# Two-layer graph network on one core: the first content of the fourth scatter table

## The diff under test

The tensor `first_dram` goes; the dense product of a block is stored into the rows of table 3 (`acc_tensors[ACCS - 1]`), which loses its fill of zeros but for its 128 spare rows. Messages with k below `OPEN` = (1 + 13 + 49 + 2) * 4 = 260, those of groups 0 to 64, go round tables 0 to 2 only; from message 260 on they go round all four, and the first of them waits until all 49 products are stored. The steps take one group each (groups 0 to 62) where they had two of every three groups (to group 94); in every third group a `support` block and a step now follow each other, and the step waits for the eviction of the block from bank 7. The stage that sums the tables loads four pieces per block instead of five, and adds three times instead of four.

```diff
@@ -57,8 +57,8 @@
     z_dram = nc.dram_tensor("z_dram", [rows, D], F32).ap()
     sup_dram = nc.dram_tensor("sup_dram", [rows, D], F32).ap()
     count_dram = nc.dram_tensor("count_dram", [P, BLOCKS * P], F32).ap()
-    first_dram = nc.dram_tensor("first_dram", [rows, D], F32).ap()
     acc_tensors = [nc.dram_tensor(f"acc{k}", [rows + P, D], F32).ap() for k in range(ACCS)]
+    first_dram = acc_tensors[ACCS - 1]
     base_dram = nc.dram_tensor("base_dram", [GROUPS], I32).ap()
     wide_dram = nc.dram_tensor("wide_dram", [GROUPS], I32).ap()
 
@@ -165,9 +165,10 @@
 
 
         lend = lender(room[:])
-        accs = lend(ROOM, (ACCS + 1) * D)
+        accs = lend(ROOM, ACCS * D)
         y0 = accs[:, :, 0:D]
         xo0 = lend(ROOM, D)
+        lend(ROOM, D)
         x1_t = lend(2, KT, P)
         z_out = lend(2, D)
         w_s = lend(KT, D)
@@ -370,11 +371,12 @@
             return (n - m + rings - 1) // rings
 
         def acc_of(k):
-            return k % ACCS
+
+            return k % (ACCS if k >= OPEN else ACCS - 1)
 
         def acc_before(k):
 
-            return k - ACCS if k >= ACCS else None
+            return next((j for j in range(k - 1, -1, -1) if acc_of(j) == acc_of(k)), None)
 
         def sup_after(g):
 
@@ -390,8 +392,9 @@
         def step_after(g):
 
 
-            j = 2 * (g // EVERY) + g % EVERY - 1
-            return j if g % EVERY and j < 1 + BATCHES + BLOCKS else None
+            return g if g < 1 + BATCHES + BLOCKS else None
+
+        OPEN = (1 + BATCHES + BLOCKS + 2) * GROUP
 
         def step_kind(j):
             if j == 0:
@@ -399,10 +402,10 @@
             t, i = (j - 1) // (KT + 1), (j - 1) % (KT + 1)
             return ("turn", t) if i == 0 else ("product", t * KT + i - 1)
 
-        def bank7_free(eng, g):
+        def bank7_free(eng, g, here=False):
 
             steps = [step_kind(step_after(i))[0] for i in range(g) if step_after(i) is not None]
-            sups = sum(sup_after(i) is not None for i in range(g))
+            sups = sum(sup_after(i) is not None for i in range(g + here))
             if sups:
                 eng.wait_ge(sup_out, EARLY + sups)
             if "degrees" in steps:
@@ -466,7 +469,8 @@
             sp.wait_ge(b0_in, 16)
             sp.dma_start(acc_tensors[1].rearrange("(b p) d -> p b d", p=P),
                          b0_rows.rearrange("p (o d) -> p o d", o=1).broadcast_to([P, BLOCKS + 1, D])).then_inc(acc_ready[1], 16)
-            for k in range(2, ACCS):
+            sp.dma_start(acc_tensors[ACCS - 1][rows:rows + P, :], zeros).then_inc(acc_ready[ACCS - 1], 16)
+            for k in range(2, ACCS - 1):
                 sp.dma_start(acc_tensors[k].rearrange("(b p) d -> p b d", p=P),
                              zeros.rearrange("p (o d) -> p o d", o=1).broadcast_to([P, BLOCKS + 1, D])).then_inc(acc_ready[k], 16)
             sp.wait_ge(flag_ready, 1)
@@ -475,7 +479,7 @@
                 sp.wait_ge(hit_added, HC)
                 sp.dma_start(count_dram, tables[:, 0:BLOCKS * P]).then_inc(count_stored, 16)
             with sp.Else():
-                sp.dma_start(first_dram.rearrange("(b p) d -> p b d", p=P),
+                sp.dma_start(first_dram[0:rows, :].rearrange("(b p) d -> p b d", p=P),
                              zeros.rearrange("p (o d) -> p o d", o=1).broadcast_to([P, BLOCKS, D])).then_inc(first_zero, 16)
             for s in range(2 * XT, BLOCKS):
                 sp.wait_ge(sup_done, s - XT + 1)
@@ -504,7 +508,6 @@
                     sp.wait_ge(n0.normed, i - ROOM + 1)
                 for k in range(ACCS):
                     sp.dma_start(accs[:, q, k * D:(k + 1) * D], acc_tensors[k][i * P:(i + 1) * P, :]).then_inc(accs_in[q], 16)
-                sp.dma_start(accs[:, q, ACCS * D:(ACCS + 1) * D], first_dram[i * P:(i + 1) * P, :]).then_inc(accs_in[q], 16)
                 if i == ROOM:
                     sp.dma_start(w_s, w_self.rearrange("(k p) n -> p k n", p=P)).then_inc(ws_in, 16)
             all_stored(sp, n0, ROOM)
@@ -545,6 +548,9 @@
                     if k % GROUP == 0:
                         pool.wait_ge(to_ready, k // GROUP + 1)
                     pool.wait_ge(msg_ready, k + 1)
+                    if k == OPEN:
+                        for q in range(2):
+                            pool.wait_ge(first_stored[q], 16 * uses(q, 2, BLOCKS))
                     if before is None:
                         pool.wait_ge(acc_ready[acc_of(k)], 32 if acc_of(k) == 0 else 16)
                     else:
@@ -1029,10 +1035,10 @@
 
             def sum_accs(i):
                 q = i % ROOM
-                dve.wait_ge(accs_in[q], 16 * (ACCS + 1) * (i // ROOM + 1))
-                for k in range(1, ACCS + 1):
+                dve.wait_ge(accs_in[q], 16 * ACCS * (i // ROOM + 1))
+                for k in range(1, ACCS):
                     ins = nc.vector.tensor_tensor(y0[:, q, :], y0[:, q, :], accs[:, q, k * D:(k + 1) * D], ALU.add)
-                    if k < ACCS:
+                    if k + 1 < ACCS:
                         then(ins)
                 ins.then_inc(n0.y_ready, 1)
 
@@ -1231,7 +1237,7 @@
                         bank7_free(pe, G)
                         support(sup_after(G))
                     if step_after(G) is not None:
-                        bank7_free(pe, G)
+                        bank7_free(pe, G, True)
                         step(step_after(G))
             with pe.Else():
                 for s in range(EARLY, BLOCKS):
```

## The program it belongs to

```python
# layer 0: weighted messages, summed at src
support = x @ W0
out = segment_sum(edge_weight[:, None] * support[dst], src, N)
x = layernorm(x + out + b0)
# layer 1: mean over in-edges, summed at dst
agg = segment_sum(x[src], dst, N)
deg = segment_sum(ones, dst, N)
rst = x @ W_self.T + (agg / maximum(deg, 1)[:, None]) @ W_neigh.T + b
x = layernorm(x + relu(rst))
```

## The kernel as it stood

| | |
|---|---|
| median of 3 runs | 2764.44 us (2762.54 to 2770.14) |
| profiled execution | 2760.58 us, span 2758.8 us |
| heavy groups | until about 194 us |
| messages (first and last indirect add issued) | 217.3 and 1521.2 us |
| loads and sums of the tables | from 1529.94 us to about 1761 us |
| gathers and layer 1 | the rest |

### One profiled run, no edit

One profiled execution on the slowest core, in us unless ns is written; L12 is line 12 of the kernel. 1 busy time (PEld: TensorE's weight loads), 2 busy tenths in 40 slices (PEclk: granted clock), 3 DMA queues, 4 the chain that ended last, 5 costly groups with the idle time before them and its releaser, 6 DMA issues. The chain is left out here.

```text
span 2758.8 us, 31881 instructions
## 1 busy us (share of the span) xinstructions
PE 2340.2 (85%) x8168; PEld 1136.1 (41%) x8168; DVE 1541.7 (56%) x4578; ACT 966.1 (35%) x1748; POOL 1780.3 (65%) x1362
## 2 busy tenths in 40 slices
PE   6658898899898888877776599878999999999997
PEld 2224444444444444443342244333444444444443
DVE  7676555554555555555553688432455555666664
ACT  1224555554555544444444244300111111222221
POOL 1006888888887888888888300165677777777772
PEclk9999999999999999999998799998999999999999
DMA  9948999999999999999999999776777777777773
GB/s 343 400 156 131 169 164 168 165 169 161 166 164 162 164 146 140 141 148 136 141 140 136 325 397 403 277 259 225 239 233 223 225 225 227 229 235 235 231 232 104
DMA packets 265883, 574.85 MB, mean 208 GB/s; under 512 B 31629, under 2 KB 31866, under 8 KB 265566
## 3 DMA queue, kind: packets, MB, share of 16 engines
q0 software_dynamic: 151424, 354.51, 68.0%
q1 hardware_dynamic: 78222, 151.08, 15.2%
q10 hardware_dynamic: 36048, 67.12, 6.8%
HBM read 301.20 MB, written 284.23 MB: 212 GB/s over the span
## 5 line engine op out<-in xcount | busy, mean ns | idle before, releaser
L553 POOL DMA_INDIRECT acc<-room x676 | 1071.8, 1586 | 438.6 <-ACT room L699 233.7
L597 POOL DMA_INDIRECT room<-z_dram,idx_all x676 | 675.3, 999 | 487.8 <-issue 423.8
L1208 PE MATMUL bank<-room 128*128 128x512 f32 x1352 | 699.2, 641 | 7.4 <-ACT room L699 7.3
L1305 PE MATMUL bank<-room,sel 128*128 128x512 f32 x1352 | 626.9, 609 | 35.2 <-ACT room L793 24.8
L699 ACT ACTIVATE room<-bank 128x512 f32<-128x512 f32 x676 | 396.9, 595 | 546.4 <-DMA acc<-room 521.0
L985 DVE SCALAR_TENSOR_TENSOR room<-agg,in_hi,room 128x512 f32<-128x512 f32 x169 | 127.2, 752 | 589.9 <-ACT room L654 588.0
L1305 PEld LDWEIGHTS bank<-room,sel 128*128 128x128 f32 x1352 | 255.9, 195 | 337.3 <-issue 299.9
L793 ACT CAST room<-sel 128x512 bf16<-128x512 f32 x169 | 104.3, 617 | 779.3 <-DVE sel L1074 776.7
L1200 PE MATMUL bank<-room 128*128 128x128 f32 x1352 | 201.6, 296 | 195.5 <-issue 180.8
L1208 PEld LDWEIGHTS bank<-room 128*128 128x128 f32 x1352 | 245.8, 204 | 196.4 <-issue 146.3
L1200 PEld LDWEIGHTS bank<-room 128*128 128x128 f32 x1352 | 180.7, 203 | 301.5 <-issue 301.2
(11 more groups left out here) (150 smaller groups left out, 2141.7 us busy)
## 6 DMA issues: line engine op xcount, KB each, us to landing
room<-acc SPq DMA_DIRECT2D x196, 256.0 KB, 5.5
acc<-agg SPq DMA_DIRECT2D x3, 12800.0 KB, 74.8
acc<-in_x ACTq DMA_DIRECT2D x1, 12544.0 KB, 66.0
first_dram<-agg ACTq DMA_DIRECT2D x49, 256.0 KB, 4.7
room<-first_dram SPq DMA_DIRECT2D x49, 256.0 KB, 6.6
x_dram<-room ACTq DMA_DIRECT2D x49, 256.0 KB, 5.4
z_dram<-room ACTq DMA_DIRECT2D x49, 256.0 KB, 5.6
room<-z_dram SPq DMA_DIRECT2D x49, 256.0 KB, 4.1
```

The source lines that it names most:

```text
L553: nc.gpsimd.indirect_dma_start(acc_tensors[acc_of(k)], bass.IndirectOffsetOnAxis(to_all[:, HC + k:HC + k + 1].bitcast(U32), axis=0), msg[: ...
L597: nc.gpsimd.indirect_dma_start(gathered[:, slot, :], None, z_dram, bass.IndirectOffsetOnAxis(idx_all[:, k:k + 1].bitcast(U32), axis=0),).t ...
L1208: nc.tensor.matmul(psum_msg[c][:], mix[:, q, c * P:(c + 1) * P], win[:, q, :], start=True, stop=True).then_inc(msg_summed, 1)
L1305: nc.tensor.matmul(psum_sum[q][:], sel[:, q, c, :], gathered[:, slots + c, :], start=c == 0, stop=c == GROUP - 1)
```

## On the chip

The kernel now needs 1.2% more time.

The kernel after takes 2798.72 us (median of 4 runs, 2791.99 to 2803.22), the kernel before 2764.93 us in the runs beside it: a ratio of 1.0118, 95% interval 1.0092 to 1.0144, or 34 us slower. The profiled execution has a span of 2798.8 us, 40.0 us more than before.

What follows compares the result with a forecast made beforehand. The prediction took POOL's indirect adds to pace the message stage and DMA to bound the table sums. 2764 + 39 for three tables - 24 for the load made 2779, put at 2776 us for shorter landings, range 2744 to 2806.

Steps and rivals of the forecast that it cites:

- the step that the forecast put first: Message stage: with three tables, landing plus restart exceeds three issues (5.55 us) and sets the pace of the first 260 messages.
- The term that was mis-sized: Message stage, first 260 messages: (5.9 + 0.3) / 3 = 2.07 us each, 0.15 us more, 39 us in all (15 to 60).
- The way to the other side: Message stage: landing falls to about 5.4 us, saved loads count in full, about 2745 us; chance of faster by over 0.3% 0.30.
- The stage that sums the tables: End of kernel, DMA-bound: one piece less per block saves 31 us, but PE becomes the limit, so 24 us.
- The fill: Before the messages: table 3's dropped fill lies under the heavy groups, whose end DVE and PE set, and gives nothing.
- The steps: Message stage: steps crowded into 63 groups lengthen PE's work, but the slower pace makes room; no time added.

## Afterwards

### Why the prediction had the side and the cause, and missed the size

**The main cause.** The kernel became slower because the first 260 messages had three tables to go round instead of four. Two adds into one table must not overlap, so a message costs at least (landing + the time until the next add starts) / tables. With three tables alone, and nothing else of the change, the first 65 groups of messages took 573.7 us instead of 503.8, and the kernel 2840.15 us instead of 2763.66. The whole change made it 581.3 us. This was the step that the forecast put first, and it holds. The adds waited for their table and not for their message: in the changed kernel 74% of the first 260 started within 1.0 us of the landing of the one before them in their table, while their messages had been ready for a median of 10.8 us. The Trainium skill ("DMA: Bandwidth & Descriptors", section "Rules for kernel authors") says that beside an accumulating DMA another access of the same bytes must wait for its semaphore. The kernel keeps to that, with one wait per table; no run here left the wait out.

**The term that was mis-sized.** The forecast took 0.15 us more per message, 39 us in all (36 in its last figure), and 77.5 us were measured, 0.30 us per message. It had taken 5.9 us for the landing and 0.30 us behind it. The 0.30 us are the idle time that the timeline prints between two adds on a busy POOL; they are not the time from a landing to the start of the add that waits for it. That time is 0.75 us at the least and 0.79 us in the median. A replay with the real landings of the kernel after, in which each add starts at the later of 1.85 us behind the add before it and the landing of its table's last add plus a fixed time, gives 536.6 us from message 0 to message 259 with 0.3 us, 568.0 us with 0.75 us, and 571.8 us with 0.8 us; measured are 577.4 us. So this step alone is worth 31 to 35 us, nearly as much as the whole forecast of the term. That the forecast's pace of 2.07 us meets the replay with 0.3 us (259 x 2.07 = 536) is luck: the mean landing was 5.70 us and not 5.9, which would give 2.00 us and 518 us, and the unevenness of the landings, which an average leaves out, made up for it.

**The way to the other side.** The forecast named shorter landings as the way in which the kernel could become faster, with landings of 5.4 us. They did become shorter: a mean of 6.04 us with four tables, 5.70 us in the kernel after with three, and 4.97 us in a run with two. The Trainium skill says in the same page, section "Latency and other measured facts", that lighter HBM load means a smaller fixed cost; the three runs agree in direction, though none of them tells HBM from the queue, or fewer adds in flight from adds that come more slowly. But 5.70 + 0.8 = 6.5 us is still well above the 5.55 us that three issues take. Slack of one issue, 1.85 us, had been worth more than it looked, because it hid the 0.8 us as well as the late landings.

**The stage that sums the tables.** The forecast said 24 us saved, with PE as the next limit. From the landing of the last message to the end the time fell by 26.3 us, and with that load and its addition taken out of the kernel before it fell by 23.7 us. PE was busy 59.15 of 60 us there afterwards, 54.4 before. This step holds in size and in reason.

**The fill.** The forecast said that the fill of the fourth table lies under the heavy groups and gives nothing, since DVE and PE set their end. This step was wrong, by 10.1 us in the other direction: the first message started at 207.2 us instead of 217.3. Before the messages come the heavy groups, a loop of PE and DVE. One of them took about 6.2 us while fills alone filled the DMA queues, at 386 to 409 GB/s, and 4.4 us without one. With a fill of the same size put back into the changed kernel the first message started at 217.3 us again, and the kernel took 2814.21 us instead of 2798.72. DVE and PE do set the end of the heavy groups, but their loop is slowed by the traffic beside it: DVE's idle time between two dependent additions was about 0.8 us during a fill and 0.2 us after it. With the fill back the time lay above the forecast's range, which ended at 2806 us: that the measured time lay inside it is in part luck, a saving that the forecast did not have beside a table term that it had too small.

**The steps.** The dense product of the heavy groups is made in steps between the messages, and the change crowds them into fewer groups. The forecast said that the slower pace makes room for them. With the crowded steps alone, and four tables, the first 65 groups took 3.2 us more, and the kernel 2772.78 us, a ratio of 1.0034 (1.001 to 1.0058). In the changed kernel PE waited 52.4 us for ACT to free the bank of the steps, where it was 22.4 us with four tables, but POOL never had to wait for it: after the first eight, the messages lay ready for 3.5 us or more before their adds. So there was room on PE and ACT, as the forecast said. The changed kernel still took 7.6 us more for the 65 groups than the kernel with three tables alone. A replay like the one above, with 0.8 us and the landings of each, gives 571.8 and 565.8 us from message 0 to message 259, where 577.4 and 569.2 were measured: 6.0 of these 8.2 us came with later landings (5.70 us in the mean, 5.65 with the tables alone). Whether the steps made them later stays open; it is a small difference between two single executions.

The sum as forecast was +36 for the tables, -24 for the load, 0 for the fill and 0 for the steps, 2776 us. As measured it was about +70 for the tables, -26 for the load, -10 for the fill and +8 for what the rest of the change added in the 65 groups, and with 0.7 us less in the last landing and 0.3 in the rest, 40 us in the profiled execution and 34 us between the medians.

### What to carry to other kernels

When dependent DMAs rotate over n targets, the price of a step is (landing + restart) / n, and it is nearly free as long as it stays under the issue time; measure the restart as the distance from a landing to the start of the instruction that waited for it, not as the idle time between instructions that did not wait. To see which of two waits held an instruction, compare when each of them ended; the releaser that the profile names can be the other one. The margin of a rotation that "waits for nothing" can be a single slot: check it before lending one of its buffers to something else, even for a third of the time. And a bulk fill under a latency-bound loop is not free just because no engine waits for it: compare the loop's period with and without the fill in the same trace.

### What the runs showed of the hardware

The indirect adds landed sooner when fewer were in flight: means of 6.04, 5.70 and 4.97 us over the first 260 with four, three and two tables. In each of these runs no add started sooner than 0.75 us after the landing of the one before it in its table, and with two tables the median was within 0.01 us of that.

The fills, at 386 to 409 GB/s, stretched a loop of DVE, PE and ACT from 4.4 to 6.2 us per round without making one addition of it slower. The view of the kernel before, DVE's additions of the hits between 100 and 158 us and between 162 and 190 us, shows it within one kernel:

```profile
L949 DVE TENSOR_TENSOR agg<-bank,agg x37: 557/584/619, 100.5 to 157.3; 128x392 f32 x37
...
  DVE agg L949: 20.5, 25
...
L949 DVE TENSOR_TENSOR agg<-bank,agg x25: 561/595/617, 162.2 to 189.2; 128x392 f32 x25
...
  DVE agg L949: 1.5, 7
```

The rate of all DMAs together does not explain it alone. From 50 to 70 us they moved 409 to 410 GB/s too, but half of that was the copy of `x` into table 0, from DRAM to DRAM, and only half was fills from SBUF; a round then took 4.6 us (19 additions from 50.2 to 71.0 us, four to a round). The 6.2 us came when that copy had landed, at 72 us, and the fills had the DMA engines to themselves.

Between two of these additions DVE waits for the first to be finished and reads a register from SBUF for the address of the next. Which of the two takes longer beside the fill was not tried, nor whether it matters that the fill reads the same memory, which would fit the times before 72 us. What makes up the 0.75 us from a landing to the next start stays open too.
